# A transformer block on eight cores: the difference of two gelus computed by GpSimd in place of VectorE

## The diff under test

The subtraction `g1 - g0` leaves VectorE's `interpolate` and becomes an instruction of GpSimd, on the same tiles. It waits for the second gelu of its step, and VectorE's product now waits for a new semaphore, `diff_p`, that it raises. In GpSimd's program it stands where VectorE's program has the step before's interpolation; the last step's stands at `act`, for which GpSimd's loop now also goes through `post`.

```diff
@@ def interpolate(k): (VectorE)
-                e.wait_ge(sem["gelu_a"], k + 1)
-                linked(engine.tensor_tensor(g1[:, i, :], g1[:, i, :], g0[:, i, :], ALU.subtract))
-                link()
+                e.wait_ge(sem["diff_p"], k + 1)
                 e.wait_ge(sem["u_v"], k + 1)
                 linked(engine.tensor_tensor(g1[:, i, :], g1[:, i, :], n16[:, nb3, :], ALU.mult))
@@ def item(a): (GpSimd)
+                elif kind == "w1" and a[2] == 1 and a[1] > 0:
+                    difference(a[1] - 1)
+                elif kind == "act":
+                    difference(a[1])
@@ GpSimd
+            def difference(k):
+                i = k % 2
+                e.wait_ge(sem["gelu_a"], k + 1)
+                engine.tensor_tensor(g1[:, i, :], g1[:, i, :], g0[:, i, :], ALU.subtract).then_inc(sem["diff_p"], 1)
@@
             for pre, fill, post in plan.ffn:
-                for a in pre + fill:
+                for a in pre + fill + post:
                     item(a)
```

More of the change, by code:

```diff
@@ L504 @@
         "chain_v const_v ones_v st0_v rs0_v st1_v rs1_v ap1_v ap2_v tr1_v tr2_v trp_v qk_v sq_v v_v gm_v gmb_v gg_v gb_v "
-        "rec_v att_v proj_v x1_v st2_v rs2_v b1_v b2_v nf_v u_v act_v t32_v res_v").split()
+        "rec_v att_v proj_v x1_v st2_v rs2_v b1_v b2_v nf_v u_v act_v t32_v res_v diff_p").split()
 def build():
```

## The program it belongs to

```python
x = x + attention(layernorm(x))          # x: 16 x 2048 x 1024 f32, 16 heads of 64
def pwlin_gelu_basic(x, ...):            # _PWL_X: 33 points on [-4, 4], spacing 0.25
    xq = float2fix(x, mantissa_bits_in)  # a multiple of 1/256
    y = jnp.interp(xq, _PWL_X, _PWL_Y)   # exact gelu at the points
    y = jnp.where(xq > 4.0, xq, jnp.where(xq < -4.0, jnp.float32(0.0), y))
    return float2fix(y, mantissa_bits_out)
h = layernorm(x) @ w1 + b1               # 1024 -> 4096, rounded to 1/256
h = pwlin_gelu_basic(h, 8, 8)
x = x + float2fix(h @ w2 + b2)           # 4096 -> 1024
```

## Where the time went without the edit

| | before |
|---|---|
| three runs | 2198.29, 2214.51, 2360.37 us (median 2214.51) |
| profiled execution, its time | 2195.19 us |
| its span, slowest core | 2193.7 us (cores 2181.4 to 2193.7) |
| mean granted TensorE clock, cores | 0.988 to 0.996 |
| PE busy | 2024.5 us, 92% |
| ACT busy | 1522.9 us, 69% |
| DVE busy | 1268.0 us, 58% |
| POOL busy | 198.3 us, 9% |

### One profiled run, no edit

How to read it: one execution, slowest core, us unless ns; L and a number is a source line. 1 busy time by engine, 2 the same in 40 slices (tenths; PEclk the granted TensorE clock), 3 DMA queues, 4 the chain that set the end, 5 groups by cost and what they waited for, 6 DMA issues and landing times.

```text
span 2193.7 us, 50075 instructions; the slowest of 8 cores (2181.4 to 2193.7 us)
## 1 busy us (share of the span) xinstructions
PE 2024.5 (92%) x19344; PEld 1054.0 (48%) x19344; DVE 1268.0 (58%) x2152; ACT 1522.9 (69%) x1607; POOL 198.3 (9%) x274
## 2 busy tenths in 40 slices
PE   3899999999999999999978779999999999999989
PEld 1455555555555555555553334444444444444434
DVE  3355543322322334436528997778777877787772
ACT  3599999999999999999983334454544444544430
POOL 0111111221111211012220000000000000000000
PEclk9999999999999999999999999999999999999999
DMA  8654434241521322118755553433334443333331
GB/s 192 121 98 75 72 53 63 34 108 22 87 35 25 43 49 57 42 51 221 197 129 183 186 157 113 123 131 112 116 135 135 135 128 132 120 119 110 105 101 68
DMA packets 168249, 229.28 MB, mean 105 GB/s; under 512 B 93904, under 2 KB 98000, under 8 KB 168016
## 3 DMA queue, kind: packets, MB, share of 16 engines
q1 hardware_dynamic: 81296, 164.13, 24.1%
q0 software_dynamic: 86720, 61.94, 16.9%
HBM read 211.38 MB, written 54.53 MB: 121 GB/s over the span
## 4 chain that ended last, share of the span: by engine, by line
PE 36%; ACT 21%; issue 20%; DVE 17%; DMA 5%; DVEq 1%; SPq 1%; ACTq 0%; POOL 0%; POOLq 0%
ACT PT L1154 19%; PE ps L811 10%; PE ps L800 9%; PE ps L764 5%; PE ps L783 4%; DVE g L1055 3%; DVE nf L1057 3%; DVE g L1052 3%; DMA w1s<-w1d 3%; PE ps L668 3%; PE ps L682 3%; ACT g L1171 2%; DMA wv<-wqkv 1%; PE ps L696 1%; DVE nf L1043 1%
## 5 line engine op out<-in xcount | busy, mean ns | idle before, releaser
L1154 ACT ACTIVATE PT<-ps,gb 128x1024 bf16<-128x1024 f32 x1024 | 1031.7, 1250 | 13.0 <-PE ps L764 12.6
L800 PE MATMUL ps<-xn,w1s 128*128 128x512 bf16 x2048 | 777.5, 381 | 24.5 <-DMA w1s<-w1d 21.9
L811 PE MATMUL ps<-w2b,gbuf 128*128 128x512 bf16 x2048 | 735.0, 381 | 7.8 <-DVE gbuf L1069 6.7
L1170 ACT ACTIVATE g<-nf 128x1024 f32<-128x1024 int16 x128 | 135.3, 1057 | 434.3 <-DVE nf L1043 434.3
L764 PE MATMUL ps<-qp,kp 64*128 64x256 bf16 x4096 | 315.8, 272 | 45.6 <-ACT PT L1154 41.4
L783 PE MATMUL ps<-vt,PT 128*128 128x65 bf16 x8192 | 343.6, 194 | 6.1 <-issue 4.3
L783 PEld LDWEIGHTS ps<-vt,PT 128*128 128x128 bf16 x8192 | 281.5, 98 | 115.5 <-issue 115.5
L800 PEld LDWEIGHTS ps<-xn,w1s 128*128 128x128 bf16 x2048 | 201.0, 98 | 271.4 <-issue 41.9
L811 PEld LDWEIGHTS ps<-w2b,gbuf 128*128 128x128 bf16 x2048 | 200.8, 98 | 246.4 <-issue 12.9
L764 PEld LDWEIGHTS ps<-qp,kp 64*128 64x128 bf16 x4096 | 166.7, 94 | 242.0 <-issue 233.9
L668 PE MATMUL ps<-xn,wqk 128*128 128x512 bf16 x1024 | 261.3, 379 | 1.6 <-DVE gm L960 1.0
(11 more groups left out here) (92 smaller groups left out, 1196.9 us busy)
## 6 DMA issues: line engine op xcount, KB each, us to landing
w1s<-w1d SPq DMA_DIRECT2D x256, 256.0 KB, 4.1
xin<-x1s SPq DMA_DIRECT2D x64, 512.0 KB, 5.2
xin<-x SPq DMA_DIRECT2D x35, 512.0 KB, 5.1
out<-xin SPq DMA_DIRECT2D x32, 512.0 KB, 3.0
x1s<-xin POOLq DMA_DIRECT2D x23, 512.0 KB, 3.3
xext<-x SPq DMA_DIRECT2D x16, 512.0 KB, 5.0
wqk<-wqkv POOLq DMA_DIRECT2D x32, 256.0 KB, 6.3
attd<-att POOLq DMA_DIRECT2D x128, 64.0 KB, 2.7
```

The lines of the kernel that those rows point to most:

```text
L800: ins = engine.matmul(ps[:, 2 * (k % 2) + h, :], w1s[:, i % 5, dc, :], xn2[:, b % 2, dc, :], start=(dc == 0), stop=(dc == NDC - 1))
L811: ins = engine.matmul(ps[:, plan.bank[unit], :], gbuf[b % 2][:, hm, tt * 128:(tt + 1) * 128], w2b[:, hm, nb * 512:(nb + 1) * 512], start=( ...
L1154: engine.activation(PT[:, n % 6, :].rearrange("q (h n) -> q h n", h=2), ps[:, 2 * sl:2 * sl + 2, :], AF.Exp, bias=gb[:, g:g + 1], scale=SC ...
```

## A guess before measuring

A serial ScalarE and VectorE loop was taken to bound the feed-forward steps: 7.11 - 1.40 + 2.4 + 0.1 = 8.2 us. Some 114 steps add 99 us to 2198 us: about 2300 us, range 2260 to 2350.

## Timing with the edit

Slower: a run takes 5.1% more time than it did.

The changed kernel took 2312.25 us (median of 4 runs, 2307.93 to 2432.19). The ratio to the kernel before is 1.0513, with a 95% interval of 1.047 to 1.0555: slower by about 5%. The first runs of before contain some in which one die was disturbed, so its median (2263.24 us over four runs) is not what the ratio rests on; an undisturbed run of before took 2198.29 us, and seven later runs on another occasion had a median of 2192.04 us. The two profiled executions took 2195.19 and 2311.38 us, with spans of 2193.7 and 2309.8 us.

A forecast was written before the change was run, and what follows sets the result against it.

The forecast's parts named there:

- The main cause: Feed-forward stage: a serial loop of ScalarE and VectorE sets the step, 7.11 us, rising to 8.2 us with GpSimd's difference.
- The duration of the difference: GpSimd's difference in the feed-forward loop: assumed 2.4 us, bounds 1.7 and 3.1, about twice VectorE's 1.23 us.
- The loss per step: Feed-forward steps after the projection: some 114 lose 0.87 us each, from 7.34 to 8.2 us, +99 us.
- The row statistics fit into the wait: Feed-forward steps: VectorE's residual additions and row statistics fit its longer wait, so nearly all steps take 8.2 us.
- The projection steps hide it: The 14 steps before 1300 us, nearly 10 us each with the projection's matmuls, hide the loss.

## Review

### Why the prediction came near the time, and which of its steps failed

**The main cause is as forecast.** The prediction said that the feed-forward steps run at the pace of a serial loop (masked copy, two gelus, difference, product, sum, masked copy), although TensorE is 96% busy, and that GpSimd's longer difference goes into it whole. The quiet step went from 7.11 to 8.27 us. GpSimd's 2.35 us in place of VectorE's 1.23 us give 1.12 us of it, and the handovers 0.04 us. Two runs show that it is the place in the loop and not GpSimd as such. With VectorE masking the next step before it interpolates the last, and the same differences on GpSimd, the kernel took 2167.56 us in place of 2312.25 us. With the difference still on VectorE, and one more 1.23 us instruction of VectorE in the loop of the kernel before, it rose from 2192.04 to 2360.99 us.

**The duration of the difference was close.** It was assumed, from no row, at about twice VectorE's, 2.4 us; it measured 2.35 us, 1.92 times. The Trainium skill's GPSIMD Engine Reference, section 3.1, gives a ratio of 1.96 for a float32 `tensor_tensor` of 2048 elements; the trace agrees, with 1.92 at 1024 elements.

**The loss per step was undersized.** The forecast took 0.87 us from each of 114 steps, +99 us: a loop of 8.21 us against an average of 7.34 us between 1300 and 2100 us. This is the term of the sum that was mis-sized. From the 17th difference to the last the measured means were 7.26 and 8.36 us, a loss of 1.10 us over 111 steps, or +121.8 us. Some 0.08 us of the miss come from the average, which still held projection steps of over 9 us (a projection step is one of the first sixteen, which also hold the second sequence's output projection). Another 0.06 us are the quiet step, at 8.27 us and not 8.21 us, and 0.09 us are steps longer than that.

**"The row statistics fit into the wait" failed, in five steps.** The prediction put VectorE's residual additions and row statistics at nothing beside its longer wait, so that nearly all steps would take 8.2 us. For the additions this held: of the last 111 steps 96 took 8.3 us from product to product and ten 8.5 to 8.6 us. In the five that hold VectorE's small statistics instructions, one of these could not run beside GpSimd's difference. Two timelines of the changed kernel show such a step, first GpSimd, then VectorE:

```profile
1846.55 2.38 POOL L1247 TENSOR_TENSOR g<-g 128x1024 f32<-128x1024 f32 x1 [5.93 <-ACT g L1169]
1856.31 2.35 POOL L1247 TENSOR_TENSOR g<-g 128x1024 f32<-128x1024 f32 x1 [7.38 <-ACT g L1169]
```

```profile
1840.79 1.23 DVE L1053 TENSOR_TENSOR g<-g,n 128x1024 f32<-128x1024 f32 x1 [2.86 <-POOL g L1247]
...
1846.54 0.16 DVE L858 SCALAR_TENSOR_TENSOR nt<-nt 128x4 f32<-128x4 f32 x1
1846.81 2.13 DVE L860 SCALAR_TENSOR_TENSOR nt<-nt 128x4 f32<-128x4 f32 x1
1849.04 0.16 DVE L856 TENSOR_TENSOR nt<-nt 128x4 f32<-128x4 f32 x1
...
1850.29 1.23 DVE L1053 TENSOR_TENSOR g<-g,n 128x1024 f32<-128x1024 f32 x1
```

An instruction of four elements that takes 0.16 us took 2.13 us and ended with GpSimd's difference, at 1848.9 us. The step took 9.50 us from product to product, not 8.2 us. Each of the five steps has such an instruction, of 2.12 to 2.28 us, and takes 9.49 to 10.01 us, 1.2 to 1.7 us more than the quiet step. In the kernel before, the five steps with these statistics took 8.86 to 9.06 us, 1.8 to 2.0 us more than the quiet step, so the longer wait took up only about a quarter of their excess. In the changed kernel the five account for about 6.6 of the 10 us that lie between 111 quiet steps of 8.27 us and the mean of 8.36 us.

**"The projection steps hide it" failed.** The steps that hold the second sequence's projection (the first 16; the prediction counted 14) were thought to absorb the loss and were put at nothing. They gained 8.2 us in all: there VectorE was the limit, almost without a gap, and losing the difference shortened a typical step from 10.21 to 9.31 us, though four of the 16 became longer. The forecast looked at the projection's matmuls in TensorE and not at what VectorE does for them.

The two misses had opposite signs, +23 us in the later steps and -8 us in the first sixteen, so that the time came so near is in part luck. The time of 2312.25 us lies 12 us above the forecast 2300 us and inside the range of 2260 to 2350 us; the change itself was undersized, as the measured ratio of 1.0513 has 5.1% where 2300 us over the 2198 us it started from has 4.6%.

### What to carry to other kernels

In this kernel, moving an operation to an idle engine helped only where the engine that it left was the limit. In the projection steps VectorE had hardly a gap and a typical step got 0.9 us shorter; in the others the operation stayed in a serial loop, so its longer duration (2.35 against 1.23 us) and not VectorE's load set the price. Follow one turn of such a loop from start to start before trusting a 96% busy share: TensorE looked like the limit, but the loop of 7.11 us was. A different order of the same instructions in one engine's queue (masking ahead of interpolating) took the kernel before from 2192.04 to 2166.74 us, and with it the placement of the difference no longer mattered (2167.56 us with it on GpSimd).

### What the runs showed of the hardware that was not expected

An instruction of VectorE can stand still until an operation of GpSimd ends. In the changed kernel the instructions with both inputs in SBUF did: the four-element one, issued 0.26 us after GpSimd's, took 2.13 in place of 0.16 us, and the projection's bias addition (`xin` and `bpbc`) 1.20 in place of 0.69 us. The addition just ahead of it, with one input in PSUM, and the row statistics of line 850, with one SBUF input, kept their 0.69 and 0.68 us, though both ran beside GpSimd's difference (1242.59 to 1244.96 us). With VectorE's masking moved ahead of its interpolation, the masked copy had a mean of 0.77 us and the cast one of 0.91 us, though each has one input only; both took 0.43 us in that order with the difference on VectorE. It goes both ways: GpSimd's difference had a median of 2.35 us (2355 ns) and a mean of 2.47 us in that order, with a longest of 3.06 us:

```profile
L1247 POOL TENSOR_TENSOR g<-g x128: 2339/2355/3063, 1158.3 to 2097.1; 128x1024 f32<-128x1024 f32 x128
```

The Trainium skill's SBUF — State Buffer, "Who interferes with whom", says that VectorE and GpSimd contend for one shared pair of ports, that an instruction of VectorE with two SBUF inputs or in a 2-port mode holds it, and that the later of the two waits for the whole of the other. The trace agrees: the blocked four-element instruction ended within 0.02 us of GpSimd's difference. That the masked copy and the cast ran in such a 2-port mode is not shown by a run here.
